# Row maxima of the attention scores: two heads per reduction in two adjacent PSUM banks

## What was changed

In groups 1 to 3 the unmasked maxima of two heads form one item: two matmuls fill banks 5 and 6, now one tensor, and one reduction of 128 x 1024 takes both maxima. A masked maximum stays an item of one bank and always uses bank 7, as does the turn. Items alternate, two heads and one masked, until the 12 double ones are used up; four masked ones follow. A group has 28 items instead of 40. Before an item TensorE waits for the last earlier item in the same bank or banks. The items are spread over the steps by count, and six instead of eight are taken ahead. Group 0 keeps its banks and instructions.

```diff
--- before.py
+++ after.py
@@ -66,17 +66,40 @@
 LATE = [("pair", i) for i in range(len(PAIRS))] + [b for b in range(NBANK) if BANKS[b][:2] == (3, 3)]
 NFIRST = FIRST + len(LATE)
 STREAM = [(0, b) for b in range(FIRST)] + [(0, b) for b in LATE]
+
+
+
+WHOLE = [("two", s, c, h) for c in range(QT) for s in range(c + 1, QT) for h in range(0, HPG, 2)]
+CUT = [("one", c, c, h) for c in range(QT) for h in range(HPG)]
+ITEMS = [item for two, one in zip(WHOLE, CUT) for item in (two, one)] + CUT[len(WHOLE):]
+NITEM = len(ITEMS)
+FIRST_LATER = next(i for i, item in enumerate(ITEMS) if item[2] > 0)
 for _g in range(1, NG):
-    for _b in range(NBANK):
+    for _b in range(NITEM):
         STREAM.append((_g, _b))
         if _b == (TURN_AT if _g > 1 else 1):
             STREAM.append((_g - 1, "turn"))
 STREAM.append((NG - 1, "turn"))
 
 RING = 3
+
+
+def ring_of(i):
+
+    g, b = STREAM[i]
+    if i < NFIRST:
+        return (i % RING,)
+    return (0, 1) if b != "turn" and ITEMS[b][0] == "two" else (2,)
+
+
+def last_in(i):
+
+    return sorted({max(j for j in range(i) if r in ring_of(j)) for r in ring_of(i) if any(r in ring_of(j) for j in range(i))})
+
+
 KST = 4
 
-AHEAD = 8
+AHEAD = 6
 PROLOGUE = NFIRST + 1 + AHEAD
 
 EARLY = {2: (0, 2), 3: (4, 4), 4: (5, 5)}
@@ -132,7 +155,7 @@
 def stream_slots():
 
     slots = [[] for _ in range(NSTEP)]
-    total, per = sum(step_cost(j) for j in range(KT)), NBANK + 1
+    total, per = sum(step_cost(j) for j in range(KT)), NITEM + 1
     for g in range(NG - 1):
         done = 0
         for j in range(KT):
@@ -391,7 +414,10 @@
 
 
         ps2 = [ctx.enter_context(nc.psum_tensor(f"ps2_{i}", [P, 2, CH], f32)) for i in range(2)]
-        bank = {i: ctx.enter_context(nc.psum_tensor(f"bank{i}", [P, CH], f32)) for i in range(4, 8)}
+        bank = {4: ctx.enter_context(nc.psum_tensor("bank4", [P, CH], f32))}
+        both_banks = ctx.enter_context(nc.psum_tensor("bank56", [P, 2, CH], f32))
+        bank[5], bank[6] = both_banks[:, 0, :], both_banks[:, 1, :]
+        bank[7] = ctx.enter_context(nc.psum_tensor("bank7", [P, CH], f32))
         tr = ps2[0]
         sig_ps = tr[:, :, :].rearrange("p r c -> p (r c)")
         sig_row = [sig_ps[0:1, 0:3 * D], sig_ps[0:1, 3 * D:4 * D]]
@@ -870,7 +896,7 @@
 
                     act.wait_ge(s_m[g - 1], 16)
                 act.wait_ge(s_mt, g + 1)
-                act.activation(mneg_t[:, :], ring[i % RING][0:HPG * QT, 0:P], ACT.Copy).then_inc(s_mts, 1)
+                act.activation(mneg_t[:, :], ring[ring_of(i)[0]][0:HPG * QT, 0:P], ACT.Copy).then_inc(s_mts, 1)
                 act.wait_ge(s_mts, g + 1)
                 act.dma_start(qp[g % RING][MROW:ROWS, :, :].rearrange("o h (i q) -> o (h i) q", q=P).bitcast(f32),
                               mneg_t[:, :].bitcast(f32)).then_inc(s_m[g], 16)
@@ -1076,31 +1102,35 @@
 
             def max_item(i):
                 g, b = STREAM[i]
-                psum = ring[i % RING]
-                if i >= RING:
-
-                    if STREAM[i - RING][1] == "turn":
-                        pe.wait_ge(s_mts, STREAM[i - RING][0] + 1)
+                psum = ring[ring_of(i)[0]]
+                for j in last_in(i):
+
+                    if STREAM[j][1] == "turn":
+                        pe.wait_ge(s_mts, STREAM[j][0] + 1)
                     else:
-                        pe.wait_ge(s_mx, maxes_before(i - RING) + 1)
+                        pe.wait_ge(s_mx, maxes_before(j) + 1)
                 if b == "turn":
                     pe.wait_ge(s_pm, g + 1)
                     pe.transpose(psum[0:HPG * QT, 0:P], mneg[:, :], ident[:, :]).then_inc(s_mt, 1)
                     return
-                if b not in range(NBANK):
+                if g == 0 and b not in range(NBANK):
                     pair(b[1], psum)
                     return
-                s, c, h = BANKS[b]
                 if b == 0:
                     pe.wait_ge(s_ql[g], 2 * len(Q_PARTS) * 16)
                 if g == 0:
+                    s, c, h = BANKS[b]
                     pe.wait_ge(s_kl[c], 2 * len(K_PARTS) * 16)
-                elif b == 0:
-                    pe.wait_ge(s_kfirst if g == 1 else s_kg[g], len(K_PARTS) * 16)
-                elif g == 1 and b == NCHUNK0:
-                    pe.wait_ge(s_kg[1], len(K_PARTS) * 16)
-                pe.matmul(psum[:, :], qp[g % RING][0:MROW, query_place(h), s * P:(s + 1) * P],
-                          kp[0:MROW, (HPG * g + h) // 2, c * CH:(c + 1) * CH], start=True, stop=True).then_inc(s_s1, 1)
+                else:
+                    _, s, c, h = ITEMS[b]
+                    if b == 0:
+                        pe.wait_ge(s_kfirst if g == 1 else s_kg[g], len(K_PARTS) * 16)
+                    elif g == 1 and b == FIRST_LATER:
+                        pe.wait_ge(s_kg[1], len(K_PARTS) * 16)
+                for r, hd in zip(ring_of(i), (h, h + 1)):
+                    mm = pe.matmul(ring[r][:, :], qp[g % RING][0:MROW, query_place(hd), s * P:(s + 1) * P],
+                                   kp[0:MROW, (HPG * g + hd) // 2, c * CH:(c + 1) * CH], start=True, stop=True)
+                mm.then_inc(s_s1, 1)
 
             def scores(k, r):
                 g, j, _, end = STEPS[k]
@@ -1376,7 +1406,7 @@
 
                 if g > 0:
                     dve.wait_ge(s_mt, g)
-                dve.wait_ge(s_mx, maxes_before(STREAM.index((g, "turn"))) if g == NG - 1 else NFIRST + NBANK * g)
+                dve.wait_ge(s_mx, maxes_before(STREAM.index((g, "turn"))) if g == NG - 1 else NFIRST + NITEM * g)
                 for s in range(2):
                     m = dve.tensor_reduce(mneg[:, s * HPG // 2 * QT:(s + 1) * HPG // 2 * QT].rearrange("p (r i) -> p r i", r=HPG // 2),
                                           part[g % 2][:, s:HPG:2, :, :], AX.X, ALU.max, negate=True)
@@ -1388,14 +1418,14 @@
                     if g == NG - 1:
                         group_maxima(g)
                     return
-                if b not in range(NBANK):
+                if g == 0 and b not in range(NBANK):
                     h, s, low, _ = PAIRS[b[1]]
                     dve.wait_ge(s_s1, maxes_before(i) + 1)
                     dve.wait_ge(s_ab, b[1] + 1)
-                    dve.tensor_tensor_reduce(out=ring[i % RING][:, :], in0=ring[i % RING][:, :], in1=above[b[1] % 2][:, :], scale=1.0,
+                    dve.tensor_tensor_reduce(out=ring[ring_of(i)[0]][:, :], in0=ring[ring_of(i)[0]][:, :], in1=above[b[1] % 2][:, :], scale=1.0,
                                              scalar=-3e38, op0=ALU.add, op1=ALU.max, accum_out=part[g % 2][:, h, s, low:low + 1]).then_inc(s_mx, 1)
                     return
-                s, c, h = BANKS[b]
+                _, s, c, h = ITEMS[b] if g > 0 else ("one", *BANKS[b])
                 if b == 0 and g == 1:
 
                     group_maxima(0)
@@ -1403,10 +1433,12 @@
                     dve.wait_ge(s_pm, g - 1)
                 dve.wait_ge(s_s1, maxes_before(i) + 1)
                 if c == s:
-                    dve.tensor_tensor_reduce(out=ring[i % RING][:, :], in0=ring[i % RING][:, :], in1=mask_max[:, :], scale=1.0, scalar=-3e38,
+                    dve.tensor_tensor_reduce(out=ring[ring_of(i)[0]][:, :], in0=ring[ring_of(i)[0]][:, :], in1=mask_max[:, :], scale=1.0, scalar=-3e38,
                                              op0=ALU.add, op1=ALU.max, accum_out=part[g % 2][:, h, s, c:c + 1]).then_inc(s_mx, 1)
+                elif g == 0:
+                    dve.tensor_reduce(part[g % 2][:, h, s, c:c + 1], ring[ring_of(i)[0]][:, :], AX.X, ALU.max).then_inc(s_mx, 1)
                 else:
-                    dve.tensor_reduce(part[g % 2][:, h, s, c:c + 1], ring[i % RING][:, :], AX.X, ALU.max).then_inc(s_mx, 1)
+                    dve.tensor_reduce(part[g % 2][:, h:h + 2, s, c], both_banks[:, :, :], AX.X, ALU.max).then_inc(s_mx, 1)
                 if b == 0 and g > 1:
                     group_maxima(g - 1)
 
```

## The program it belongs to

```
x = x + attention(layernorm(x), W_qkv/sigma, W_proj/sigma)   # causal, 16 heads of 16, 2048 keys
x = x + ffn(layernorm(x))      # 8 routed experts (top 2) and a shared one, every expert computed
x = x + gated_layer(layernorm(x))      # x * softplus(x@W1.T) * sum(B*C)
x = x + ffn(layernorm(x))
```

```
att = jnp.einsum('bhqd,bhkd->bhqk', q, k) * scale
att = jnp.where(causal == 0, big_neg, att)
att = jax.nn.softmax(att, axis=-1)
x   = jnp.einsum('bhqk,bhkd->bhqd', att, v)
```

## Baseline

| | |
|---|---|
| median of 3 runs | 400.5 us (399.42 to 426.92) |
| profiled execution, slowest core | span 398.4 us (cores 394.8 to 398.4) |
| TensorE matmul busy | 370.3 us, 93% |
| VectorE busy | 268.2 us, 67% |
| ScalarE busy | 225.0 us, 56% |
| GpSimd busy | 152.7 us, 38% |
| unmasked maxima, L1409 | 53.5 us in 84 instructions, 685 ns each |
| masked maxima, L1406 | 40.4 us in 60 instructions, 713 ns each |

### Its profile

How to read it: one execution, slowest core, us unless ns; L and a number is a source line. 1 busy time by engine, 2 the same in 40 slices (tenths; PEclk the granted TensorE clock), 3 DMA queues, 4 the chain that set the end, 5 groups by cost and what they waited for, 6 DMA issues and landing times.

```text
span 398.4 us, 7439 instructions; the slowest of 8 cores (394.8 to 398.4 us)
## 1 busy us (share of the span) xinstructions
PE 370.3 (93%) x2747; PEld 296.4 (74%) x2748; DVE 268.2 (67%) x648; ACT 225.0 (56%) x401; POOL 152.7 (38%) x226
## 2 busy tenths in 40 slices
PE   0578899999999999999999999999999999999996
PEld 0467756465565555555478999999999999999996
DVE  2377765888888989927336787586956769475443
ACT  1648553357777777768856763635345463553331
POOL 6456072044523543452157492031332314323231
PEclk9989999969999999999999999999999999999999
DMA  7756759479612002022046000000000000000000
GB/s 172 197 187 194 228 160 140 86 177 241 136 40 81 2 2 80 3 61 100 2 121 213 2 2 1 2 2 0 2 2 0 2 2 0 2 0 28 2 2 26
DMA packets 14204, 26.89 MB, mean 68 GB/s; under 512 B 3293, under 2 KB 7752, under 8 KB 13768
## 3 DMA queue, kind: packets, MB, share of 16 engines
q1 hardware_dynamic: 13558, 26.24, 24.8%
q10 hardware_dynamic: 610, 0.18, 0.3%
HBM read 19.01 MB, written 5.78 MB: 62 GB/s over the span
## 4 chain that ended last, share of the span: by engine, by line
PE 70%; DVE 13%; ACT 6%; DMA 4%; issue 4%; SPq 1%; POOL 0%; ACTq 0%; DVEq 0%
PE ps L990 8%; PE bank L1102 8%; PE ps L991 8%; PE ps L992 8%; PE bank L1145 6%; PE bank L990 5%; PE ps L1122 5%; PE bank L992 5%; PE bank L991 5%; DMA xs<-xk_in 4%; PE ps L1125 4%; DVE part L1409 2%; PE bank L1148 2%; DVE hf L1652 1%; ACT pr L896 1%
## 5 line engine op out<-in xcount | busy, mean ns | idle before, releaser
L990 PE MATMUL ps<-xtf,whi 128*128 128x256 f32 x320 | 91.2, 285 | 1.3 <-DVE hf L1652 1.3
L992 PE MATMUL ps<-xtf,w_lo 128*128 128x256 f32 x320 | 90.5, 283 | 0.0
L991 PE MATMUL ps<-xtf,whi 128*128 128x256 f32 x320 | 90.5, 283 | 0.0
L752 POOL TENSOR_TENSOR hh<-hf,hh 128x512 fp32r<-128x512 f32 x30 | 39.4, 1313 | 105.8 <-ACT hh L966 105.8
L966 ACT ACTIVATE hh<-hf 128x512 fp32r<-128x512 f32 x40 | 25.3, 633 | 66.7 <-DVE hf L1652 66.6
L990 PEld LDWEIGHTS ps<-xtf,whi 128*128 128x128 f32 x320 | 61.2, 191 | 2.1 <-POOL w_lo L638 1.0
L1102 PE MATMUL bank<-kp,qp 97*128 97x512 f32 x144 | 59.1, 439 | 3.2 <-DVE part L1409 1.8
L991 PEld LDWEIGHTS ps<-xtf,whi 128*128 128x128 f32 x320 | 61.2, 191 | 0.0
L992 PEld LDWEIGHTS ps<-xtf,w_lo 128*128 128x128 f32 x320 | 61.2, 191 | 0.0
L1409 DVE TENSOR_REDUCE part<-bank 128x1 f32<-128x512 f32 x84 | 53.5, 685 | 8.0 <-PE bank L1102 7.7
L1652 DVE SCALAR_TENSOR_TENSOR hf<-ps,b,sil 128x256 f32<-128x256 f32 x80 | 35.0, 478 | 33.6 <-PE ps L992 20.6
(11 more groups left out here) (220 smaller groups left out, 694.3 us busy)
## 6 DMA issues: line engine op xcount, KB each, us to landing
w_raw<-wffn_in SPq DMA_DIRECT2D x10, 768.0 KB, 7.9
k_split<-kst SPq DMA_DIRECT2D x8, 512.0 KB, 3.8
kp<-k_split SPq DMA_DIRECT2D x6, 512.0 KB, 14.8
xs<-xk_in SPq DMA_DIRECT2D x4, 512.0 KB, 12.5
qp<-q_split SPq DMA_DIRECT2D x24, 64.0 KB, 4.4
kp<-kst SPq DMA_DIRECT2D x24, 64.0 KB, 2.1
kp<-k_split SPq DMA_DIRECT2D x3, 384.0 KB, 9.6
q_split<-kst SPq DMA_DIRECT2D x2, 512.0 KB, 3.6
```

The source lines that it names most:

```text
L752: pool.tensor_tensor(hh[u % HRING][1][:, :, :], hf[u % 2][:, :, :], hh[u % HRING][0][:, :, :].bitcast(f32), ALU.subtract).then_inc(s_hlo, 1)
L990: pe.matmul(out_ap, lh, rh, start=start, stop=False)
L991: pe.matmul(out_ap, lh, rl, start=False, stop=False)
L992: return pe.matmul(out_ap, ll, rh, start=False, stop=stop)
```

## Measured

New time over old: 1.038, so slower.

The changed kernel takes 415.3 us (median of six runs, 414.5 to 416.6) against 400.8 us for the kernel before in the same rounds. The ratio is 1.038, with a 95% interval of 1.036 to 1.040, so the change made it 14.5 us slower. In some executions of any of these kernels several cores stand longer at a lower clock; ranges and medians include them, ratios do not. The spans of the eight cores went from 394.8 to 398.4 us to 410.2 to 414.9 us.

A forecast was written before the change was run, and what follows sets the result against it. From 88 to 172 us TensorE and VectorE were taken to limit the kernel alternately, meeting in the ring of three banks. 400.5 - 2 (saving) + 1.5 (coarser ring) = 400.0 us, range 396.5 to 405.0.

The forecast's parts named there:

- The saving: VectorE, groups 1 to 3: 0.09 us for each of 36 pairs, about 3.3 us, of which 60%, 2 us, counts.
- the coarser ring: Three banks: a pair is refilled only when its whole reduction has ended, one masked maximum buffered behind; loss 1.5 us in all.
- the masked maxima in a row: Four masked maxima go through a single bank, so matmul and reduction can't overlap: about 0.5 us in each group.
- the item after the turn: This item waits at once for ScalarE's copy: about 0.5 us in each group.
- The strongest way to the other side: VectorE starves 0.2 us before each of 36 pairs, adding 7 us: 405.5 us; slower by over 2% had chance 0.06.
- These waits fall partly in time that TensorE already waits: The new waits in the ring partly coincide with TensorE's existing waits, so the loss was put at 1.5 us in all.

## Review

### Why the prediction was wrong

The prediction was 400.0 us (396.5 to 405.0) with 90% on "within 2%". The time was 415.3 us against 400.8 us, 3.8% slower. The main cause is that the change takes away overlap between TensorE and VectorE in the three banks. The measure below is the stream of one group: the time on one core, at full clock, from the reduction that closes the maxima of the second group to the one that closes those of the third. VectorE has the same 27.5 us of work in it, but its idle time goes from 3.7 to 7.3 us, and the stream from 31.2 to 34.8 us.

**The saving: the instruction was priced rightly, the gain on it was not.** A reduction of 128x1024 was put at 1.22 us and measured 1226 ns; the next instruction starts 1.15 us after it, where 1.17 was forecast. But for two single ones the prediction took a third of the 1.89 us of three in a row, 0.63 us each, and that time includes the whole length of the last one. From start to start a single one takes 0.60 us. So a pair saves 0.05 us and not 0.09, which is 1.8 us of VectorE's time in three groups (an estimate from these starts) where 3.3 us were forecast. With each pair reduced by two instructions, the banks still held together, VectorE was busy 0.75 us longer in the group and the stream took 35.8 us instead of 34.8, so the double reduction is worth 1.0 us there. Against the kernel before, VectorE's busy time did not fall at all (268.2 us in all before, 268.5 us after). The Trainium skill, page "Perfetto Trace Analysis", section "Optimizing Scalar/DVE Operations", says that grouping into larger operations can pay when the engine is saturated, and that an engine which is not saturated but makes bubbles on others may serve better with smaller instructions. VectorE was busy 88% of that stretch before the change (27.46 of 31.17 us). The trace agrees with the second part only when the banks are given back one by one too: then two instructions for a pair made the stream 1.5 us shorter (34.8 to 33.4 us), while the split alone made it 1.0 us longer.

**The failed step is "I put the loss at 1.5 us in all" for the coarser ring.** It named 0.5 us a group for the masked maxima in a row and about as much for the item after the turn (the transposition that ends a group), 3 us for three groups, gave the pair that is held and refilled as one no price, and halved the sum. The item after the turn was sized about rightly: in that group its weight load waits 0.4 us and its matmul 0.2 us for ScalarE's copy. At full clock the second group lost 3.7 us and the third 1.7 us. The parts of the second group, each a difference of two runs:

- 0.5 us for the new order, the steps that items fall in and two items fewer ahead, the wait after the turn among them, not told apart further: with each bank of a pair handled by itself and the last four masked maxima sent through three banks, the stream took 31.7 us against 31.2, and the kernel 1.005 times the time before (401.9 us).
- 1.7 us for the masked maxima in a row through one bank, where the prediction had 0.5 us. One bank gave a maximum every 1.34 to 1.39 us, and VectorE stood idle 0.6 us of each, with TensorE, which works in order, held by them too. Sending the last four through three banks, and nothing else changed, brought the kernel from 1.038 to 1.023 times the time before (415.3 to 410.6 us).
- 2.5 us for holding two banks as one. The prediction had no term for this. Of it, 1.5 us is the reduction that starts only after the second matmul, and 1.0 us the refill that starts only after both are read.
- less 1.0 us for the single instruction.

Together 31.2 + 0.5 + 1.7 + 2.5 - 1.0 = 34.8 us (34.9 with the parts rounded; they are successive differences of the same runs, so that they add up proves nothing by itself). What shows the causes is that the tail brings 1.7 us whether the pair is held or not, and taking out both causes at once brings the kernel to within 0.5% of the time before. In the third group the same differences are 1.6 us for the tail, 2.5 us for the held pair and 1.2 us back for the single instruction, but with the new order and steps alone the stream was 1.15 us shorter than before, so the group lost only 1.7 us.

**The strongest way to the other side was the right one, and its size too; it was given too low a chance, 0.06.** It said that VectorE starves 0.2 us before each pair, 7 us in all. Holding the pair costs 2.5 us in each of the two groups at full clock, 0.2 us for each of 12 pairs, which is the size it named. What was missing beside it is the tail and the clock, and the range ended at 405.0 us.

**"These waits fall partly in time that TensorE already waits" was the reasoning behind the low price.** In the kernel before both engines waited for each other in turn, 12.7 us on one side and 8.2 us on the other from 88 to 172 us. That was taken as slack to hide in. It did not serve as slack: in one group VectorE's waits for the matmuls of the maxima rose from 3.5 to 8.1 us, and those of TensorE's weight loads for VectorE from 4.2 to 5.9 us as well, with TensorE's idle time going from 0.2 to 2.5 us.

**The clock was not in the sum.** In the first group the granted clock was at its lower level (1.2 GHz) for 3.4 us on four cores and 6.8 us on the other four before, and for 10.2 to 17.6 us after. The price is read from cores of one kernel. In the changed kernel the interval from the first to the second group's maxima was 37.2 us with 10.2 us at half clock, 38.0 us with 13.7 and 39.6 us with 17.1, about 0.35 us for each microsecond. In the kernel before it was 29.6 to 29.9 us with 3.4 us and 30.8 to 31.0 us with 6.8, which is 0.35 again. So 6.8 us more on core 4, which had 3.4 and then 10.2, are about 2.4 us (an estimate from these). This also goes with the slowest core, at 414.9 us with about 20 us of half clock in two stretches, being 3 to 4 us above the 411 us of most.

Why the clock stays down longer is open. TensorE had been busy 2.6 of the 5 us before it fell on core 4, against 4.1 before the change. But with pairs counted as two banks, core 4 had also been busy 2.7 of 5 us, and there the clock came back after 6.8 us. The Trainium skill, page "TensorE: Matmul & The Clock Gate", section "What's actually happening", says that the throttled state is the default and activity releases it. The trace bears out the first half at most: the clock fell after TensorE had been partly idle, but from 85 to 90 us in the changed kernel TensorE was busy 4.96 of 5 us and the clock stayed at its lower level. No run kept TensorE busy there without changing the ring, so that the idle time lengthens the low clock is not shown.

About 1.3 us of the first group's 7.4 us on core 4 remain without a part of their own, if it lost 3.7 us at full clock like the second and 2.4 us by the clock.

**A rival that fell:** items were spread over the steps by their number though a pair is two banks, and two steps of a group were 1.1 us longer. With pairs counted as two the stream stayed at 34.85 us, since other steps grew instead. With the placement left as it was and both causes taken out, 0.5 us was left, so placement costs no more than that in this group.

### What to carry to other kernels

Before two buffers are joined so that one instruction can take both, count what is left in flight: two of three banks in one unit leave one to cover the refill, and a run of small items pinned to the one remaining bank can't overlap at all. Saving fixed cost in an engine that was 88% busy was worth 1.0 us a group here, so price the hand-over (start after the last fill, refill after the last read; 2.5 us here) beside it. Compare like with like: a time from start to start for both forms of the instruction. When two engines wait for each other in turn, do not count those waits as slack without a run, and check the clock of the engine that gets new gaps.

### What the runs showed that was not expected

- With the stream of a group the same to 0.02 us (34.83 and 34.85), counting pairs as two banks moved the median from 415.3 to 429.3 us. In the profiled execution its slowest core had 30.7 us and twice 13.7 us at half clock. The other seven had 14.9 to 27.5 us of it in all, and the cores of the changed kernel 13.7 to 23.9 us. What brought the clock down on that core was not isolated; the slowest of eight cores can differ by more than the work does.
- In the kernel with the first reduction started early, four cores at 414.3 to 415.3 us and four at 407.5 to 408.2 us differ by 17.1 us of half clock from about 176 us on, 7 us of time. With the banks apart and the tail through three banks all eight cores lie between 399.2 and 400.1 us, and six runs between 401.4 and 403.0 us. With the banks apart alone, two of four runs still had cores at 411 to 417 us beside others at 403 to 406. That less waiting is what keeps the clock up is not shown.
